# A selective-scan stage: GpSimd takes the scanned states one group at a time instead of two

## The diff under test

GpSimd's `keep` and `weigh` handle one group (a copy of one column, a product of 512 columns) instead of two (two columns, 1024 columns), each 32 times a unit instead of 16. The semaphores that count keeps and weighings now count groups, and what waits for them is scaled accordingly. The other work of GpSimd keeps its place in its queue: behind group 5 (pair 2), group 17 (pair 8) and group 21 (pair 10).

```diff
--- before.py
+++ after.py
@@ -424,7 +424,7 @@
 
             def add_up(U, b):
                 j, half = b // 2, b % 2
-                pe.wait_ge(weighed, 16 * U + (16 + 2 * b + 2))
+                pe.wait_ge(weighed, GROUPS * U + (GROUPS + PARTS * b + PARTS))
                 if j == 0:
                     pe.wait_ge(y_ready, U + 2)
                 for k in range(PARTS):
@@ -566,7 +566,7 @@
 
             def copy_c(V, j):
                 act.wait_ge(misc_made, MISC * V + C_AT[j] + 1)
-                act.wait_ge(weighed, 16 * V + (4 * j + 4))
+                act.wait_ge(weighed, GROUPS * V + BLOCKS_OF_32 * (j + 1))
                 nc.scalar.activation(c_rep[:, j], misc[:], ACT.Copy).then_inc(misc_read, 1)
 
             def copy_dtu(V, half, first=False):
@@ -692,8 +692,7 @@
                 b, k = n // PARTS, n % PARTS
                 if k == 0:
                     dve.wait_ge(summed, 8 * U + ((2, 3, 1)[b] if b < 3 else b + 1))
-                if n % 2 == 0:
-                    dve.wait_ge(carried, 16 * U + (n // 2 + 1))
+                dve.wait_ge(carried, GROUPS * U + (n + 1))
                 dve.wait_ge(decayed, GROUPS * U + (n + 1))
                 dve.wait_ge(injected, GROUPS * U + (16 + n + 1))
                 nc.vector.tensor_tensor_scan(h[:, PARTS * (b % 3) + k], decay[:, n % DECAYS], inject[:, n % 3],
@@ -734,8 +733,8 @@
             dve.wait_ge(zeroed, 1)
             dve.sem_inc(injected, 16)
             dve.sem_inc(scanned, 8)
-            dve.sem_inc(weighed, 16)
-            dve.sem_inc(carried, 32)
+            dve.sem_inc(weighed, GROUPS)
+            dve.sem_inc(carried, 2 * GROUPS)
             dve.sem_inc(summed, 2)
             dve.sem_inc(misc_read, 1)
             dve.sem_inc(skip_ready, 2)
@@ -755,7 +754,7 @@
                     wi = i + (q + 2) // 4
                     if q < 2:
 
-                        dve.wait_ge(carried, 16 * U + 16)
+                        dve.wait_ge(carried, GROUPS * U + GROUPS)
                         nc.vector.tensor_scalar(carry[:, q % 2], carry[:, q % 2], w["mask"][:, bass.ds(i, 1)],
                                                 None, ALU.mult).then_inc(masked, 1)
                         dve.wait_ge(masked, 2 * i + q + 1)
@@ -789,19 +788,15 @@
                 nc.gpsimd.tensor_tensor(dt[:], soft_pos[:], dt[:], ALU.subtract).then_inc(dt_ready, 1)
 
             def keep(U, n, v):
-                pool.wait_ge(scanned, GROUPS * U + (2 * n + 10))
-                at = PARTS * (n // 2 % 3) + 2 * (n % 2)
-                nc.gpsimd.tensor_tensor(carry[:, v, 2 * n:2 * n + 2], h[:, at:at + 2, NT - 1],
-                                        zero[:].to_broadcast([C, 2]), ALU.add).then_inc(carried, 1)
+                pool.wait_ge(scanned, GROUPS * U + (n + 9))
+                nc.gpsimd.tensor_tensor(carry[:, v, n:n + 1], h[:, PARTS * (n // PARTS % 3) + n % PARTS, NT - 1:NT],
+                                        zero[:], ALU.add).then_inc(carried, 1)
 
             def weigh(U, n):
-                j = n // 4
-                at = PARTS * (n // 2 % 3) + 2 * (n % 2)
+                j, at = n // BLOCKS_OF_32, PARTS * (n // PARTS % 3) + n % PARTS
                 pool.wait_ge(misc_read, MISC * U + C_AT[j] + 2)
-                pool.wait_ge(carried, 16 * U + (32 + n + 1))
-                nc.gpsimd.tensor_tensor(h[:, at:at + 2], h[:, at:at + 2],
-                                        c_rep[:, j].unsqueeze(1).to_broadcast([C, 2, NT]),
-                                        ALU.mult).then_inc(weighed, 1)
+                pool.wait_ge(carried, GROUPS * U + (2 * GROUPS + n + 1))
+                nc.gpsimd.tensor_tensor(h[:, at], h[:, at], c_rep[:, j], ALU.mult).then_inc(weighed, 1)
 
             def end_gate(U, q):
                 pool.wait_ge(y_ready, U + 2)
@@ -818,14 +813,14 @@
             with loop(mybir.EngineType.Pool) as i:
                 for q in range(4):
                     U, V = 4 * i + q, 4 * i + (q + 1)
-                    for n in range(16):
+                    for n in range(GROUPS):
                         keep(U, n, q % 2)
                         weigh(U, n)
-                        if n == 2:
+                        if n == 5:
                             end_gate(U, q)
-                        if n == 8:
+                        if n == 17:
                             steps_dt(V)
-                        if n == 10 and q % 2 == 0:
+                        if n == 21 and q % 2 == 0:
                             store(i, U, q)
             U = 4 * PAIRS
             end_gate(U, 0)
```

## What the kernel has to compute

```python
x_dbl = u @ W_x.T
dt = softplus(x_dbl[..., :dt_rank] @ W_dt.T + b_dt)
A = -exp(A_log)
def step(h, inp):
    dt_t, B_t, C_t, u_t = inp
    dA = exp(dt_t[..., None] * A)
    h = dA * h + (dt_t * u_t)[..., None] * B_t[:, None, :]
    return (h, einsum('bdn,bn->bd', h, C_t))
y = ys.transpose(1, 0, 2) + u * D_skip
return y * silu(z) @ W_out.T
```

## Where the time went without the edit

| what | before |
|---|---|
| time, median of 3 runs | 8412.28 us (8411.77 to 8419.22) |
| the profiled execution: its time, its span | 8409.0 us, 8407.2 us |
| busy share of the span: PE, VectorE, ScalarE, GpSimd | 78%, 63%, 54%, 41% |
| busy in the mixer, 2000 to 3000 us: PE, VectorE, ScalarE, GpSimd | 703, 777, 712, 759 us |
| scans on VectorE (L699) | 2048 of 1263 ns, idle before them 711.8 us |
| outer products on VectorE (L689) | 514 of 1571 ns |

### Profiler output for the unedited kernel

One profiled execution on the slowest core, in us unless ns is written; L12 is line 12 of the kernel. 1 busy time (PEld: TensorE's weight loads), 2 busy tenths in 40 slices (PEclk: granted clock), 3 DMA queues, 4 the chain that ended last, 5 costly groups with the idle time before them and its releaser, 6 DMA issues. The chain is left out here.

```text
span 8407.2 us, 158285 instructions
## 1 busy us (share of the span) xinstructions
PE 6528.0 (78%) x54845; PEld 4246.6 (51%) x54862; DVE 5304.5 (63%) x6202; ACT 4520.1 (54%) x7719; POOL 3484.2 (41%) x2280
## 2 busy tenths in 40 slices
PE   5667677677667766667777689899998658999996
PEld 2333333333333333333333344599997326888883
DVE  4777777777777777777777668511113346666664
ACT  3777777777777777777777521233333133444441
POOL 1777777777777777777777500000000000000000
PEclk8999999998999999999999899999999889999998
DMA  1111111111111111111111100000000341222226
GB/s 61 38 38 38 38 38 38 38 38 36 35 36 34 38 38 38 38 38 38 38 38 38 66 5 0 12 0 0 0 0 0 116 167 54 62 67 63 62 62 187
DMA packets 295393, 373.39 MB, mean 44 GB/s; under 512 B 60592, under 2 KB 190000, under 8 KB 290864
## 3 DMA queue, kind: packets, MB, share of 16 engines
q1 hardware_dynamic: 294992, 368.56, 14.3%
HBM read 256.18 MB, written 112.20 MB: 44 GB/s over the span
## 5 line engine op out<-in xcount | busy, mean ns | idle before, releaser
L699 DVE TENSOR_TENSOR_SCAN mamba_h<-mamba_decay,mamba_carry,mamba_inject 128x512 f32<-128x512 f32 x2048 | 2513.6, 1263 | 711.8 <-PE mamba_inject L421 455.9
L802 POOL TENSOR_TENSOR mamba_h<-mamba_h,mamba_c_rep 128x1024 f32<-128x1024 f32 x1024 | 2473.7, 2416 | 80.2
L421 PE MATMUL mamba_inject<-sb_ident,mamba_prod 128*128 128x128 f32 x8200 | 1371.4, 298 | 993.5 <-DVE mamba_h L699 877.0
L421 PEld LDWEIGHTS mamba_inject<-sb_ident,mamba_prod 128*128 128x128 f32 x8200 | 1005.5, 151 | 1999.6 <-DVE mamba_h L699 1422.5
L595 ACT ACTIVATE mamba_decay<-mamba_dt_rep,sb_a_log 128x512 f32<-128x512 f32 x2052 | 1438.5, 713 | 805.9 <-DVE mamba_h L699 803.8
L1164 PE MATMUL sweep_bank<-sweep_run,sb_sweep 128*128 128x128 f32 x9000 | 1008.9, 274 | 16.2 <-DVE sweep_run L1181 16.2
L1164 PEld LDWEIGHTS sweep_bank<-sweep_run,sb_sweep 128*128 128x128 f32 x9000 | 1008.1, 191 | 17.1 <-DVE sweep_run L1181 17.1
L587 ACT ACTIVATE mamba_prod<-mamba_dtu_t,mamba_b_t 128x256 f32<-128x256 f32 x2056 | 966.6, 494 | 0.0
L794 POOL TENSOR_TENSOR mamba_carry<-mamba_h,mamba_zero 128x2 f32<-128x2 f32 x1024 | 477.3, 466 | 1042.3 <-DVE mamba_h L699 1037.2
L1844 ACT ACTIVATE spectral_g<-spectral_g_bank 128x1024 f32<-128x1024 f32 x512 | 524.3, 1024 | 604.2 <-PE spectral_g_bank L1808 604.2
L1827 DVE COPY spectral_g<-spectral_g_bank 128x1024 f32<-128x1024 f32 x512 | 626.5, 1224 | 347.7 <-PE spectral_g_bank L1808 336.8
(11 more groups left out here) (255 smaller groups left out, 7289.3 us busy)
## 6 DMA issues: line engine op xcount, KB each, us to landing
mamba_dt_rep<-dt_kept SPq DMA_DIRECT2D x2080, 64.0 KB, 1.9
dt_kept<-mamba_dt SPq DMA_DIRECT2D x65, 512.0 KB, 2.8
y_within<-spectral_y SPq DMA_DIRECT2D x264, 64.0 KB, 1.9
spectral_y_t<-y_within SPq DMA_DIRECT2D x66, 256.0 KB, 3.8
yhat<-spectral_z SPq DMA_DIRECT2D x33, 512.0 KB, 2.8
uhat<-forward_out SPq DMA_DIRECT2D x8, 2048.0 KB, 8.8
spectral_a<-uhat SPq DMA_DIRECT2D x32, 512.0 KB, 4.5
inverse_rows<-yhat SPq DMA_DIRECT2D x8, 2048.0 KB, 11.4
```

The costliest lines, as they stand in the source:

```text
L421: mm = nc.tensor.transpose(inject[:, n % 3, C * t:C * (t + 1)], prod[:, j % 2, t, k].rearrange("p n c -> p (n c)"), consts["ident"][:])
L699: nc.vector.tensor_tensor_scan(h[:, PARTS * (b % 3) + k], decay[:, n % DECAYS], inject[:, n % 3], carry[:, v, n:n + 1], ALU.mult, ALU.add) ...
L802: nc.gpsimd.tensor_tensor(h[:, at:at + 2], h[:, at:at + 2], c_rep[:, j].unsqueeze(1).to_broadcast([C, 2, NT]), ALU.mult).then_inc(weighed, 1)
```

## Measured

Run time went down by 1.3%.

The kernel after the change took 8298.86 us (median of 4 runs, 8297.51 to 8303.17) against 8412.03 us before (4 runs, 8410.21 to 8419.22): a ratio of 0.9865, 95% interval 0.9848 to 0.9882. That is 113 us, or 1.77 us in each of the 64 units.

The account below looks back on a forecast made before the run. No engine is full; VectorE's queue sets the pace, held up three times a unit. Before dt -1.2 us, gate +0.2, products a few tenths less: about -0.9 us a unit, x 64 = -58 us; 8360 us expected, between 8300 and 8440.

Parts of the forecast that it names:

- The gate: Where GpSimd gates y, ahead of the front chain: starts 2.4 us sooner, six groups take 11.3 us, gate +0.2 us.
- VectorE's products: VectorE's products in each unit wait less for shorter GpSimd instructions: a few tenths of a us.
- The failed step of the sum: Whole unit: terms summed to about -0.9 us, x 64 = -58 us, rounded down for later waits.
- -1.2 us before dt: Between scan 17 and dt: one GpSimd product of 1.3 us instead of 2.4, so dt comes about 1.2 us earlier.
- rounded down for what later waits take back: Allowance on the sum of -0.9 us a unit (-58 us in all) for later waits; no separate size given.
- The rival of the prediction: GpSimd behind VectorE from unit start delays the gate 1.5 us; +0.6 us a unit net, 8450 us; slower 0.17.

## Review

### Why the prediction was right in sign and half in size

**The main cause of the gain is that GpSimd weighs group 16 before scan 17 ends, so that the softplus steps for dt, and with them VectorE's product dt x u and scan 20, come earlier.** The kernel fell from 8412.0 to 8298.9 us. With only groups 16 and 17 taken singly and all others in pairs it took 8324.3 us, 88 of the 113 us. With all groups single but these two it took 8413.5 us, and with all single but dt put one group later 8413.4 us: nothing is left. The prediction had named this step and priced it at 1.2 us a unit; from scan 17 to the first dt step the traces show 3.95 us before and 2.94 after, 1.0 us. By itself that would be 64 us.

**The gate.** The prediction had y gated 0.2 us later and it came 0.2 us earlier (12.41 to 12.22 us of the unit). It had put six groups at 1.55 us each and 2 us behind VectorE's products, 11.3 us in all; from the first keep to the gate it took 10.85 us.

**VectorE's products.** The prediction had them wait less for shorter GpSimd instructions. They wait more: 1845 ns in the mean instead of 1571. One of them now meets the first dt step and takes 2.86 us, but in a time when VectorE would wait for dt in any case. The step was wrong to take shorter instructions on the other engine for a shorter wait, although GpSimd was to be busy 8 us a unit more. No run prices it by itself.

**The failed step of the sum.** The prediction added its terms for one unit and multiplied by 64: -1.2 us before dt, +0.2 before the gate, a few tenths less for VectorE's products. That makes -1.2 or -1.3 us; it wrote -0.9, "rounded down for what later waits take back". The failed step is that it put all the rest of the unit at nothing or at a small loss, as if it moved along rigidly with dt. Measured were 1.7 us a unit in the traces: the 1.0 before dt, 0.9 that came ahead of scan 17 and 0.1 behind dt, less 0.3 lost behind scan 20. About half of the 0.9 is TensorE's work for the next unit at a higher granted clock: in every second unit the product that makes dt's input and the transposes behind it took 3.47 us at a clock that rose on the way, and 4.48 where it stayed at 0.50, as it did in every unit before. Two things show that the rest of the unit is not rigid:

1. A gain of 1.0 us was lost whole. Two kernels with dt x u 1.0 us earlier than before (all single but 16 and 17; 0 to 15 single) took 8413.5 us each. Behind it TensorE goes through its queue of transposes, sums and front convolutions, the end of that queue sets scan 31, and TensorE starts it at a granted clock of 0.50 after having waited 6.6 us for VectorE. In the first of these kernels the low clock lasted until TensorE was level with the kernel before (54.98 and 55.01 us of the unit), and scan 31 started at 66.7 us in both. With repeated products ahead of TensorE's wait added to that kernel, the same queue took 16.06 us in a unit whose clock was at 1.00 behind the wait, 17.38 in one where it was at 0.50 from 50.7 to 54.1 us of the unit, and 17.79 without the repeats.
2. A gain of 2.0 us at scan 20 was kept for the most part. With scan 20 at 46.3 or 46.4 us instead of 48.3, the unit is 1.5 to 1.7 us shorter. After the change units without the store had the clock at 1.00 for the end of the product that makes dt's input and the transposes behind it (gate to scan 13: 16.18 us instead of 17.11) and again ahead of scan 24; units with it had 0.50 in the same places and took 70.73 us instead of 69.22.

With TensorE kept busy ahead of its wait, one and the same program took 8320 to 8326 us in four executions (mean granted clock 0.947 to 0.949) and 8403 to 8409 in six (0.932), with dt x u 1 us earlier than before; with dt near where it was (0.3 us earlier), the same repeated products left all ten at 8400 to 8410. So in that kernel the gain needed the earlier scan 20, and it came only with the repeated products; that it then came through the clock behind the wait is what the one kept trace, of an execution of 8326 us, shows. No run shows a rule for when: the mean clock does not order the kernels (0.934 in the kernel before, 0.912 after, 0.944 in the one with only 16 and 17 single, 0.900 and 0.932 in kernels that gained nothing or next to nothing). What the traces do show is where in the unit the low stretches lie. In six of the kernels with units of 71.7 us the one behind dt lies at the same place of every unit, and in the three faster ones it moves from unit to unit.

**The rival of the prediction**, that GpSimd always behind VectorE would delay the gate by 1.5 us, did not come about: the gate came 0.2 us earlier. Its price of +0.6 us a unit does not follow from the terms given, which make +0.3 or +0.4.

**Left open.** Why the unit came out at just 71.7 us in the kernel before and six others, and at 70 after, and whether the fixed place of the low stretches is the reason for it or follows from it; what chooses between the two groups of times of the kernel with the repeated products; and how much of the 0.7 us gained up to scan 13 would be left with the clock held at one level throughout, which was not tried.

### What to carry to other kernels

Where two engines hand work to each other in fine steps, look for the one instruction that stands, in queue order, between a late input and a result that another engine waits for, and make that one short. Here one pair of sixteen gave 88 of 113 us, and keeping that pair while splitting the other fifteen gave nothing. Do not price a loop's change as a sum of stretches when another engine's serial queue lies behind it: follow the gain to the end of the unit, and ask what TensorE's clock is when its work arrives, unit by unit: the mean over the kernel told nothing here. Test a gain in such a loop by taking parts of it, since a part of it can be worth nothing.

### What the runs showed of the hardware that was not expected

- Ten executions of one program fell into two groups 80 us (1%) apart, with mean granted clocks of 0.948 and 0.932 and nothing between.
- In an execution of the faster group units of one program came in kinds: 17.6 us from scan 20 to scan 31 where TensorE's clock stayed at 1.00 behind its wait, 18.7 to 18.9 where it fell to 0.50 for a part of that time.
- Between 2000 and 2700 us a unit of work kept its length of 71.7 us to within 0.05 us in six kernels in which scan 20 stood anywhere from 47.3 to 48.3 us and GpSimd's work differed by 8 us a unit, each with its clock's low stretch behind dt at one place of the unit; in a seventh (18 to 31 singly) the units went between 70.9 and 72.2 us about the same mean.
- A VectorE product of two SBUF tensors that met a GpSimd product of 1024 columns at its start took 3.35 us instead of 1.23; a GpSimd copy of two columns took 0.19 us by itself and 1.17 when it met a VectorE product.
